# Attention with a gated feed-forward: deep output tiles, paced loads, reciprocals by small DMAs, V units moved, and the last product as whole 128x128 matmuls

### Which function is being tuned?

```python
xn = layernorm(x)                                # x: (4, 4096, 1024)
q = split_heads(xn @ Wq) + pos                   # 16 heads of 64
k = split_heads(xn @ Wk) + pos
v = split_heads(xn @ Wv)
attn = softmax(causal(q @ k.T * 1024 ** -0.5))
s = merge_heads(attn @ v) @ Wo
g = silu((silu(xn @ wg.T) * (xn @ wu.T)) @ wd.T) # wg, wu: (3072, 1024), wd: (1024, 3072)
out = x + s * g
```

### What was edited?

- The denominators of blocks 0 to 25 (FAR = 26) are copied to memory by VectorE, cut by four small DMAs into a 128 x 16 tile, added and inverted there by VectorE, stored to DRAM and read back by two DMAs that repeat them over the partitions. The last six blocks keep logarithm and exponential. A block is scaled seven batches behind its sums, and not four.
- Of the 16 V units of pair 5's batches, eight move to those of pair 6. The order of V units and that of key units is changed.
- g and x tiles are 16 deep, the result is written over g, and the first loads start in pair 6, paced by the scores. wo has a place of its own (that of the even V tile) and lands in eight paced loads during pair 6.
- Two output units start at batches 3 and 6 of the last pair with six of eight parts. Five units of the last quarter do seven of eight parts before the last block is scaled, in banks that the scores had used.
- Output units are computed inside the batches as whole 128x128 matmuls, no longer as four strips of 32 columns.

The diff, cut:

```diff
@@ -156,12 +156,9 @@
 
 def pair_units(p):
 
-    kq = [("k", p, g) for g in range(8)] + [("q", p, g) for g in range(NJ)]
     out = []
-    for i, u in enumerate(kq):
-        out.append(u)
-        if i % 4 == 3:
-            out.append(("n", p, i // 4))
+    for i, (kind, first) in enumerate((("k", 4), ("k", 0), ("q", 0))):
+        out += [(kind, p, first + g) for g in range(4)] + [("n", p, i)]
     return out + [("b", p, 0)]
 
 
...
@@ -179,8 +176,8 @@
     for b in batches:
         left = sum(base_time(x) for x in batches if x >= b)
         room = (left + todo) / (batches[-1] - b + 1) - base_time(b)
-        if not n_v:
-            room = max(room, todo / max(1, batches[-4] - b))
+        if not n_v or v_first:
+            room = max(room, todo / max(1, batches[-3] - b))
         last, ended = b == batches[-1], False
         while queue or v_units or open_unit:
...
@@ -195,7 +192,8 @@
                         break
                     continue
                 behind = head is not None and not small and \
-                    1.0 - len(queue) / n_kq <= 1.12 * (1.0 - len(v_units) / max(1, n_v)) + 0.04
+                    (1.0 - len(queue) / n_kq <= 1.12 * (1.0 - len(v_units) / max(1, n_v)) + 0.04
+                     if not v_first else not v_units)
                 if head is not None and not small and (behind or not v_units):
                     open_unit = [queue.pop(0), 0]
                 elif v_units:
...
@@ -256,34 +254,41 @@
 
 FILL = [[] for _ in range(NBATCH)]
 for _p in range(NP - 1):
-    spread_pair(_p, [("v", _p // 2 + 1, c) for c in range(16 * (_p % 2), 16 * (_p % 2) + 16)]
-                if _p < 6 else [])
+    spread_pair(_p, [("v", _p // 2 + 1, c) for c in V_ORDER[16 * (_p % 2):16 * (_p % 2) + 16]]
+                if _p < 5 else [("v", 3, c) for c in (V_ORDER[16:24] if _p == 5 else V_ORDER[24:32])],
+                _p == 6)
 STRIPS = True
+FAR = NJ * (NP - 2) + 2
 END_B = PB * (NP - 1)
-spread_out([("o", q, e) for q in range(3) for e in range(EC)][:3 * EC - 3],
+spread_out([("o", q, e) for q in range(3) for e in range(EC)], [END_B + 3, END_B + 6],
            range(END_B + 9, NBATCH), [END_B + 9, END_B + 15, END_B + 26])
-LATE = [(("o", 2, _e), 0, EC) for _e in range(EC - 3, EC)]
-END = [(("o", 3, _e), 0, EC) for _e in range(EC)]
+EARLY = [(("o", 3, _e), 0, EC - 1) for _e in range(2)]
+LATE = [(("o", 3, _e), 0, EC - 1) for _e in range(2, 5)]
+END = [(("o", 3, _e), EC - 1 if _e < 5 else 0, EC) for _e in range(EC)]
 
 UNIT = {}
-for _u, _lo, _hi in FIRST + [x for f in FILL for x in f] + LATE + END:
+for _u, _lo, _hi in FIRST + [x for f in FILL for x in f] + END:
     if _hi == parts(_u):
         UNIT[_u] = len(UNIT)
 N_FIRST = len(FIRST)
 BANK, BEFORE, _last = [], [], {}
 for _n in range(len(UNIT)):
-    _bank = _n % 4 if _n < N_FIRST else _n % 2
+    _end = _n - UNIT[("o", 3, 0)]
+    _bank = _n % 4 if _n < N_FIRST else 2 + _end if 2 <= _end < 6 else _n % 2
     BANK.append(_bank)
     BEFORE.append(_last.get(_bank))
     _last[_bank] = _n
 
 
 def kq_ready(p):
-    return 1 + max(UNIT[("k", p, 7)], UNIT[("q", p, NJ - 1)])
-
-
-def v_ready(p):
-    return 1 + UNIT[("v", p // 2, NT - 1)]
+    return 1 + max(UNIT[("k", p, 3)], UNIT[("q", p, NJ - 1)])
+
+
+def v_ready(p, j):
+    return 1 + max(UNIT[("v", p // 2, c + 4 * j + 3)] for c in (0, OT))
+
+
+OTHERS_READ = 1 + max(UNIT[("k", NP - 1, 7)], UNIT[("v", NP // 2 - 1, NT - 1)])
 
 
 
...
@@ -361,16 +367,17 @@
         (XR + 14336, XR + 15360, SMALL + 1376, SMALL + 2400))]
     wqk = at("wqk_s", NB_, [2 * E])
 
-    wo = halves(at("wo_s", XN, [EC * E]), EC)
-    os_ = [at(f"os{i}", XN + 16384 + 2048 * i, [512], F32) for i in range(8)]
-    gs = [at(f"gs{i}", XN + 32768 + 2048 * i, [512], F32) for i in range(8)]
-    xs = [at(f"xs{i}", XN + 49152 + 2048 * i, [512], F32) for i in range(8)]
+    wo = halves(at("wo_s", H + 73728, [EC * E]), EC)
+    gs = [at(f"gs{i}", XN + 32768 * (i < 8) + 2048 * (i % 8), [512], F32) for i in range(16)]
+    xs = [at(f"xs{i}", XN + 16384 + 32768 * (i < 8) + 2048 * (i % 8), [512], F32) for i in range(16)]
 
     ident = at("ident_s", SMALL, [128])
     ones = at("ones_s", SMALL + 256, [128])
...
@@ -459,23 +469,56 @@
 
                 def load(i):
                     rows, cols = out_unit(i)
-                    sync.dma_start(out=gs[i % 8][:], in_=gsp[rows, cols]).then_inc(g_landed[i % 8], 16)
-                    sync.dma_start(out=xs[i % 8][:], in_=d["x_t"][rows, cols]).then_inc(xt_landed[i % 8], 16)
+                    sync.dma_start(out=gs[i % 16][:], in_=gsp[rows, cols]).then_inc(g_landed[i % 16], 16)
+                    sync.dma_start(out=xs[i % 16][:], in_=d["x_t"][rows, cols]).then_inc(xt_landed[i % 16], 16)
 
                 for par in range(2):
                     sync.wait_ge(g_spilled[par], 16 * 2 * EC)
+
+                def inverse_moved(blk):
+                    d = den[blk % 2]
+                    sync.wait_ge(sm_read, blk + 1)
+                    if blk >= 2:
+                        sync.wait_ge(part_done, blk - 1)
+                    for odd in range(2):
+                        for hd in range(2):
+                            row = 64 * odd + 32 * hd
+                            sync.dma_start(out=parts_in[blk % 2][64 * hd:64 * hd + 64, 8 * odd:8 * odd + 8],
+                                           in_=d[row:row + 1, :].rearrange("p (a b) -> p a b", b=8)
+                                           ).then_inc(den_moved, 16)
+                    sync.wait_ge(rec_done, blk + 1)
+                    sync.dma_start(out=inv[blk % 2], in_=inverse[:]).then_inc(inv_stored, 16)
+                    sync.wait_ge(inv_stored, 16 * (blk + 1))
+                    if blk >= 1:
+                        sync.wait_ge(ao_done, blk)
+                    row = inv[blk % 2].rearrange("(h p) f -> h (p f)", h=2)
+                    for pair in range(2):
+                        sync.dma_start(out=rs[64 * pair:64 * pair + 64, :],
+                                       in_=row.unsqueeze(1).broadcast_to([2, 32, 512])
+                                       ).then_inc(inv_landed, 16)
+
+                for blk in range(FAR):
+                    inverse_moved(blk)
+                sync.wait_ge(fill_full, OTHERS_READ)
+                for i in range(8):
+                    sync.wait_ge(sc_done, PAIR * (NP - 2) + 36 + 4 * i)
+                    load(i)
                 sync.wait_ge(fill_full, kq_ready(NP - 1))
-                for i in range(8):
+                for i in range(8, 16):
+                    if i >= 10:
+                        sync.wait_ge(sc_done, PAIR * (NP - 1) + 2 * (i - 9))
                     load(i)
                 for i in range(4 * EC):
                     rows, cols = out_unit(i)
                     sync.wait_ge(out_ready, i + 1)
-                    sync.dma_start(out=d["out_t"][rows, cols], in_=os_[i % 8][:]
-                                   ).then_inc(out_stored[i % 8], 16)
-                    if i + 8 < 4 * EC:
-                        load(i + 8)
-                for i in range(8):
-                    sync.wait_ge(out_stored[i], 16 * EC // 2)
+                    sync.dma_start(out=d["out_t"][rows, cols], in_=gs[i % 16][:]
+                                   ).then_inc(out_stored[i % 16], 16)
+                    for m in range(4 * EC - 16):
+                        if min(2 * m + 2, m + 10) == i:
+                            sync.wait_ge(out_stored[m], 16)
+                            load(m + 16)
+                for i in range(16):
+                    sync.wait_ge(out_stored[i], 16 * 2)
 
             @block.gpsimd
             def _(gpsimd):
...
-                gpsimd.wait_ge(fill_full, kq_ready(NP - 1))
-                gpsimd.dma_start(out=wo, in_=wo_rows).then_inc(wo_landed, 16)
+                gpsimd.wait_ge(av_done, PAIR * (NP - 2))
+                for rc in range(NP):
+                    gpsimd.wait_ge(sc_done, PAIR * (NP - 2) + 6 + 4 * rc)
+                    gpsimd.dma_start(out=wo[:, rc, :], in_=wo_rows[:, rc, :]).then_inc(wo_landed, 16)
 
             @block.tensor
             def _(tensor):
@@ -624,7 +669,11 @@
                     else:
                         _, q, ec = unit
                         if lo == 0:
-                            tensor.wait_ge(wo_landed, 16)
+                            tensor.wait_ge(wo_landed, 16 * NP)
+                            tensor.wait_ge(ao_done, NJ * (NP - 2))
+                        if lo <= 6 < hi:
+                            tensor.wait_ge(ao_done, NJ * (NP - 1))
+                        if hi == EC:
                             tensor.wait_ge(ao_done, NJ * (NP - 1) + q + 1)
                         for rc in range(lo, hi):
                             for lane in lanes:
...
@@ -653,8 +702,8 @@
                 def values(k):
                     p, j, i, pieces = STEP[k]
                     if is_first(k):
-                        if j == 0:
```

(112 more changed lines are left out.)

### Where does the old version spend its time?

The page is one execution under the profiler, slowest core; times in us unless marked ns, Lnnn a source line. Parts: engine busy times, 40 slices in busy tenths (PEclk is TensorE's granted clock), DMA queues, the critical chain, the costliest instruction groups (busy, mean ns, idle before and its releaser), DMA issues.

```text
span 1348.2 us, 37221 instructions; the slowest of 8 cores (1332.1 to 1348.2 us)
## 1 busy us (share of the span) xinstructions
PE 1261.6 (94%) x14677; PEld 597.1 (44%) x14677; DVE 592.7 (44%) x1211; ACT 733.5 (54%) x802; POOL 36.7 (3%) x62
## 2 busy tenths in 40 slices
PE   3899999999999999999999999999999998887897
PEld 1444444444444444574444444444444444332333
DVE  5735465554421111354444353443544544434436
ACT  1321221212111111019889888898888988999661
POOL 2000000000000000000000000000000000000000
PEclk9899999999999999999999999999999999999999
DMA  9414433426135353210010110100101001027886
GB/s 253 125 26 61 103 79 58 99 32 94 25 55 101 74 100 71 48 26 9 3 18 2 18 18 3 18 3 3 18 3 18 3 3 18 2 33 176 194 212 204
DMA packets 31303, 81.17 MB, mean 60 GB/s; under 512 B 3744, under 2 KB 3872, under 8 KB 31008
## 3 DMA queue, kind: packets, MB, share of 16 engines
q0 software_dynamic: 7520, 28.31, 14.2%
q1 hardware_dynamic: 23184, 50.37, 13.7%
q10 hardware_dynamic: 432, 0.10, 0.0%
HBM read 90.31 MB, written 16.78 MB: 79 GB/s over the span
## 4 chain that ended last, share of the span: by engine, by line
PE 79%; ACT 9%; issue 6%; DVE 3%; DMA 2%; ACTq 0%; DVEq 0%; POOL 0%; SPq 0%; POOLq 0%
PE sc L555 16%; PE pf L602 10%; PE sc L646 10%; PE sc L579 8%; ACT ex L766 8%; PE av L666 7%; PE pf L610 6%; PE pf L632 4%; PE av L555 4%; PE sm L555 4%; PE av L579 4%; PE sm L685 3%; DMA wgu<-wgu 1%; DMA xo<-x_own 1%; ACT xn L718 1%
## 5 line engine op out<-in xcount | busy, mean ns | idle before, releaser
L766 ACT ACTIVATE ex<-sc,bias 128x1024 bf16<-128x1024 f32 x544 | 573.8, 1110 | 140.7 <-PE sc L646 138.0
L555 PE MATMUL sc<-xn,wgu 128*128 128x512 bf16 x1024 | 233.5, 386 | 5.4 <-ACT xn L718 4.0
L646 PE MATMUL sc<-qq,kk 64*128 64x512 bf16 (+3 forms) x1280 | 190.6, 349 | 27.6 <-ACT ex L766 24.3
L602 PE MATMUL pf<-xn,wqk_s 128*32 128x512 bf16 (+1 forms) x2736 | 192.3, 381 | 0.0
L666 PE MATMUL av<-ex,vv 128*32 128x512 bf16 (+3 forms) x2560 | 172.7, 349 | 13.6 <-DVE ex L918 10.2
L555 PEld LDWEIGHTS sc<-xn,wgu 128*128 128x128 bf16 x1024 | 100.9, 99 | 128.3 <-issue 14.4
L646 PEld LDWEIGHTS sc<-qq,kk 64*128 64x128 bf16 x1280 | 56.2, 93 | 171.4 <-issue 166.6
L735 ACT ACTIVATE tg<-sc 128x512 f32<-128x512 f32 x64 | 38.2, 597 | 165.4 <-PE sc L555 165.4
L610 PE MATMUL pf<-wv,xn 128*32 128x256 bf16 (+1 forms) x3200 | 123.6, 274 | 0.6
L579 PE MATMUL sc<-h,wd 128*128 128x512 bf16 x528 | 115.8, 379 | 0.0
L685 PE MATMUL sm<-ex,ones_s 128*32 128x512 bf16 (+3 forms) x1280 | 111.0, 349 | 0.0
(11 more groups left out here) (87 smaller groups left out, 965.5 us busy)
## 6 DMA issues: line engine op xcount, KB each, us to landing
wgu<-wgu POOLq DMA_DIRECT2D x24, 512.0 KB, 6.8
xo<-x_own SPq DMA_DIRECT2D x16, 512.0 KB, 16.8
xr<-x_oth SPq DMA_DIRECT2D x16, 512.0 KB, 5.9
g_spill<-ag SPq DMA_DIRECT2D x32, 256.0 KB, 3.6
gs<-g_spill SPq DMA_DIRECT2D x32, 256.0 KB, 8.1
xs<-x_t SPq DMA_DIRECT2D x32, 256.0 KB, 9.0
out_t<-os SPq DMA_DIRECT2D x32, 256.0 KB, 5.5
wd<-wd POOLq DMA_DIRECT2D x8, 768.0 KB, 8.4
```

What stands on the lines that cost most here:

```text
L555: mm = tensor.matmul(dst, wgu[hc % 4][:, first + ec * 128:first + (ec + 1) * 128], xn_group(q)[:, ec, :], start=(ec == 0), stop=(ec == EC ...
L602: mm = tensor.matmul(dst[lane, :], wqk[:, at0 + lane.start:at0 + lane.stop], xn_group(g)[:, ec, :], start=(ec == 0), stop=(ec == EC - 1))
L646: mm = tensor.matmul(sc[k % 2][:, hd * 512 + c0:hd * 512 + c0 + w], kk[p % 2][hd * 64:(hd + 1) * 64, slot * 128:(slot + 1) * 128], qq[p % ...
L766: scalar.activation(ex[k % 8][:], sc[k % 2][:], AF.Exp, scale=SM, bias=bias[:, NJ * p + j:NJ * p + j + 1]).then_inc(exp_done, 1)
```

### How fast was the old version?

| | |
|---|---|
| time, median of 3 runs | 1346.23 us (1343.1 to 1347.86) |
| time of the profiled execution | 1349.7 us |
| its span on the slowest core (core 2) | 1348.2 us |
| TensorE matmul busy | 1261.6 us (94%) |
| ScalarE busy | 733.5 us (54%), 573.8 of it the exponentials at line 766 |
| VectorE busy | 592.7 us (44%) |
| first and last exponential of attention | 602.9 and 1315.8 us |
| 650 to 750 us: TensorE, ScalarE busy | 96.59, 88.26 us |
| product with wo | first matmul 1235.8, last 1343.3 us |
| g and x tiles from DRAM, issue to landing | 8.1 and 9.0 us (256 KB each) |

### What did the forecast say?

The prediction took TensorE to set the pace from 650 to 750 us and ScalarE from 1200 to 1250. Its terms summed to -26 us from 1346, giving 1320; it forecast 1321 us, range 1309 to 1337.

### Did it help?

Slower: a run takes 2.3% more time than it did.

The changed kernel took 1376.94 us (median) against 1344.66 us for the kernel before, a ratio of 1.0226 (95% interval 1.0187 to 1.0266). It is 2.3% slower where 2% faster had been forecast. Some executions of every kernel ran several per cent longer, with a lower granted clock on the cores of one die: ratios, their intervals and profiles leave them out, medians do not.

The account below looks back on a forecast made before the run.

Parts of the forecast that it names:

- 49 us taken from ScalarE: Attention: logarithm and both reciprocal halves of 26 blocks leave ScalarE, 49 us, nearly all beside a TensorE that is the limit.
- the way to the other side: Attention: chained DMAs land late, VectorE stands before masks, 26 blocks cost 1.5 us each, tiling eats gains: 1351 us; slower 0.06.
- about 3 us gained in pairs 0 to 4 by ScalarE's relief: Pairs 0 to 4: work leaving ScalarE gains only about 3 us, since TensorE is the limit there.
- 9 us from eight V units moved from pair 5 to pair 6: Pairs 5 and 6: moving about 7 us of TensorE work, with 3.8 us of ScalarE relief, gains 9 us.
- 9 us from the two stops of the wo product: Last pair: deep tiles and early wo and g loads remove two stops and the slow clock behind them, gaining 9 us.
- 6 us at the end: End: 35 of 64 parts of the last quarter run before the last block is scaled, gaining 6 us.
- whole matmuls, 3 us gained and 4 lost: Output units: 0.216 against 0.231 us per part gains 3 us; tiling changes twice per batch in 25 batches lose 4.

### Why was the prediction wrong?

**The main cause.** The reciprocals of 26 blocks went through DRAM, and the last step of that way was two loads, each of which repeats two rows 32 times ([2, 32] rows, an outer count of 2). The later of them landed 7.6 us after its issue, when VectorE already stood at the scaling: 64.0 us in 19 waits. Put alone into the kernel before, the reciprocals by DMA made it 2.5% slower (1378.77 us, ratio 1.0203 to 1.0297), as much as the whole change (2.3%). With them taken out of the change the kernel took 1341.43 us (ratio 0.9941 to 0.9987). With only the shape of the loads altered to 32 rows, VectorE waited 8.0 us there and the profiled execution took 1339.64 us; with four loads that kept the outer count of 2, it waited 66.8 us and took 1388.76. The traces show about two DMA engines at work on such loads, at 50 GB/s. The Trainium skill, page "DMA: Bandwidth & Descriptors", section "Rules for kernel authors", says that an outermost dimension of size c below 16 confines the whole DMA to at most c engines. The runs agree: 2.0 engines at work with an outer count of 2, and a share of 90% of all 16 reached with 32.

**Step: the detour's time was left out of the sum.** The prediction counted 49 us taken from ScalarE and gave the DMAs no duration. The diff and the time of a batch would have shown how little room there is. A pair had 34 batches in 87.7 us, 2.6 us each. Between the reciprocal (four batches behind the sums) and the scaling (seven behind) lie three, 7.7 us. The chain measured in the changed kernel, from the small sum at 639.70 to the landing at 649.97, is 10.3 us: 0.5 for sum and reciprocal, 1.4 for the store, 0.7 until the second load's issue, 7.6 for that load. It is 2.6 us too long by this count; the 19 waits average 3.4. With 32-row loads that land in 2.4 us, the last one behind 1.3 us in which SyncE issues the other three, it takes about 6 (an estimate from these rows) and fits.

**Step: the way to the other side was priced rightly, added up wrongly and thought unlikely.** The prediction named it: the DMAs land late, VectorE stands in program order before masks, each of the 26 blocks costs 1.5 us, 1351 us in all. That is the mechanism that came, and nearly its price: 35 us against the kernel without the DMA reciprocals are 1.4 us a block, 39 us against the kernel with 32-row loads 1.5. But 26 x 1.5 = 39 us on top of 1320 is 1359 us, not 1351, and the gains within the 1320 were not there either. With the chain's length left out, nothing told how likely it was: "slower" got a chance of 0.06.

How the waits got that far: VectorE is only 42% busy, but it works in program order. Behind the scaling stand masks, which TensorE's values need, and the copies that free PSUM. So a late load reached TensorE (6.68 us idle at its worst, where the cutting DMAs were late), then ScalarE, which waited for scores. Behind that idle time the granted clock was 0.50 and four score matmuls took 1.04 us, later 0.61. Mean granted clock: 0.98 in pairs 0 to 5 and 0.92 in pair 6, against 1.00 before. Pair 6 lost 17.7 us, the most of all. There the wo loads ran beside the chain; without the DMA reciprocals the same pair with the same wo loads took 85.3 us, so the loads alone do no harm. With the DMA reciprocals alone it took 89.8, with both 101.2: in the mean of the eight cores some 6 us came from their meeting. Whether the wo loads or the moved V units had the larger part in it was not tested.

**Step: about 3 us gained in pairs 0 to 4 by ScalarE's relief.** The direction is right once the loads land: 431.1 us against 438.4, 7.3 us. Mis-sized, but small beside the rest: TensorE was busy 421.3 of the 438.4 us, and 419.8 of the 431.1.

**Step: 9 us from eight V units moved from pair 5 to pair 6.** This failed. Without the DMA reciprocals the two pairs took 85.5 + 85.3 = 170.8 us, before 87.7 + 83.5 = 171.2. With them and the 32-row loads, so with the relief of ScalarE in pair 6 that the 9 us included, the eight cores took 168.3 to 178.5 us for the two. The prediction had read "ScalarE is the limit" from 1200 to 1250 us, which is mostly the first part of pair 7, and had not read the time of pair 6: at 83.5 us it was already the shortest. Levelled out (without the DMA reciprocals), each of the two pairs has 78 us of TensorE and 77.5 us of ScalarE in 85 us: neither is full, and ScalarE waited for scores 15.4 us over both, as it had before (16.1).

**Step: 9 us from the two stops of the wo product.** They did go (granted clock 1.00 in the whole last pair), but on the slowest core alone was there so much to win. Core 0 of the kernel before never stood longer than 0.7 us at this product and took 91.9 us for that pair, and three other cores took 91.5 to 91.8. The changed last pair holds three more output units: 24 parts x 0.231 = 5.5 us, and 25 x 0.12 = 3 us for the whole matmuls; 91.9 + 8.5 = 100.4, and 99.7 was measured with the logarithms back (98.2 to 102.0 over the cores). Against the 103.3 us of the slowest core that leaves 3.6.

**Step: 6 us at the end.** Right: from the last exponential to the end 32.4 us before, 26.6 with the DMA reciprocals out (26.5 in the changed kernel).

**Step: whole matmuls, 3 us gained and 4 lost.** The gain was not there: seven whole matmuls took 1.62 us, 0.231 each, like the strips. The forecast had set an average over a short row of strips, which holds a fixed part, against whole matmuls in a long row (eight in 1.73 us in the feed-forward part); a further part costs about 0.21 us in either form. The loss was there: values behind whole matmuls took 0.55 us in place of 0.43, 0.12 x 25 = 3 us. With strips put back in the kernel without the DMA reciprocals the last pair was 2.7 us shorter in the mean of the eight cores, and the whole kernel not measurably different (ratios 0.9970 and 0.9964). The Trainium skill, page "TensorEngine Tiling (Array Packing)", section "Key Properties", says that changing the tiling mode drains TensorE; the 0.12 us per batch agrees with that, though no run counts drains.

Together: the rest of the change is worth 0.4% (about 5 us, by its interval 2 to 8), where some 23 of the forecast's 26 us lay outside pairs 0 to 4, and the reciprocals' detour with these loads costs about 35 us more (1341.43 to 1376.94).

### What carries over to other kernels?

Before work is sent from a busy engine through DMAs, add up its chain, hop by hop with issue, landing and shape, against the time at which the next engine reaches its wait, and look at what stands behind that wait in program order: an engine that is 42% busy still stops two others. Give a broadcast load a large outer count, by one DMA for each repeated row (here 32 in place of 2: 8.0 us of waits in place of 64.0). And read stage by stage, on more than the slowest core, before counting idle time as a gain: pair 6 was already short, and the stops existed on some cores only.

### What did the runs show of the hardware?

- Two loads of 64 rows of 2 KB each, as [2, 32] rows and in flight together, kept about 2 of 16 DMA engines at work between them (50 GB/s), and the later landed in 7.6 us; in 32-row pieces the median from issue to landing was 2.4 us.
- Small DMAs landed in 1.4 us (4 KB from memory to DRAM) and 2.2 us (2 KB from one partition of memory to 64) in the median, at most 4.1 and 6.6, and their issue on SyncE took 0.33 and 0.58 us each: four issues of the second kind are as long as one landing.
- Whole 128x128 matmuls between tiled ones cost 0.12 us per batch, seen in the tiled matmuls behind them and not in their own time; each further part cost about 0.21 us, whole or in four strips.
